# Embedding gathers issued with at most one still to land, in a DLRM tower kernel

## The edit

POOL gets two semaphores that its gathers count up in turn, in place of one for each part. Before it issues gather k it waits until gather k-2 has landed. Those who need a part (TensorE's `turn_part`, SyncE's loads of K) wait on both semaphores for all the gathers up to that part. The counter `issued`, POOL's nop that raised it, and TensorE's wait on it in `block_u` go. Parts 3 to 6 of the first tile are turned one block later, ahead of blocks 7, 11, 17 and 22.

```diff
-OWED = 5
+FLYING = 2
+
+def landed(t, pairs, k):
+    return 16 * ((t * FIELDS + 2 * pairs + FLYING - 1 - k) // FLYING)
...
-def gathers_due(at):
-    return sum(gather_at(t, f) <= at for t in range(1, TILES) for f in range(FIELDS))
...
-FIRST_TURN_AT = {0: 0, 2: 1, 4: 2, 6: 3, 10: 4, 16: 5, 21: 6}
+FIRST_TURN_AT = {0: 0, 2: 1, 4: 2, 7: 3, 11: 4, 17: 5, 22: 6}
...
-        first_gathered = [sem(f"first_gathered{p}") for p in range(len(FIRST_PARTS))]
-        gathered = [[sem(f"gathered{b}_{p}") for p in range(len(PARTS))] for b in range(EMBS)]
+        gathered = [sem(f"gathered{k}") for k in range(FLYING)]
-        issued = sem("issued")
...
                 for f in range(FIELDS):
-                    parts = PARTS if t else FIRST_PARTS
-                    part = next(p for p, (_, stop) in enumerate(parts) if f < 2 * stop)
-                    arrived = gathered[t % EMBS][part] if t else first_gathered[part]
+                    k = t * FIELDS + f
+                    if k >= FLYING:
+                        pool.wait_ge(gathered[k % FLYING], 16 * (k // FLYING))
...
                     nc.gpsimd.indirect_dma_start(
                         emb[t % EMBS][:, f * EMBED:(f + 1) * EMBED], None, tables[f],
                         bass.IndirectOffsetOnAxis(ap=ids_sb[:, t, f:f + 1], axis=0),
-                    ).then_inc(arrived, 16)
-                    if t > 0:
-                        pool.nop().then_inc(issued, 1)
+                    ).then_inc(gathered[k % FLYING], 16)
...
-                        first, last = FIRST_PARTS[p]
-                        sp.wait_ge(first_gathered[p], 16 * 2 * (last - first))
+                        for k, arrived in enumerate(gathered):
+                            sp.wait_ge(arrived, landed(0, FIRST_PARTS[p][1], k))
...
             def turn_part(t, part):
...
+                first, stop = (PARTS if t else FIRST_PARTS)[part]
+                for k, arrived in enumerate(gathered):
+                    pe.wait_ge(arrived, landed(t, stop, k))
...
             def block_u(t, n):
-                due = gathers_due(t * NB + n - OWED)
-                if due > gathers_due(t * NB + n - OWED - 1):
-                    pe.wait_ge(issued, due)
```

## The computation

```python
e = jnp.stack([tbl_0[ids[:, 0]], ..., tbl_31[ids[:, 31]]], axis=1)   # (1024, 32, 64)
p, q = e[:, ROW_IDX], e[:, COL_IDX]                                  # 496 pairs
z = jnp.einsum('bne,hne,bnh->bn', p, kernel, q)
h = jnp.concatenate([z, dense_ctx], axis=1)
h = jnp.maximum(h @ W_top1 + b_top1, 0.0)
h = jnp.maximum(h @ W_top2 + b_top2, 0.0)
y = h @ W_top3
```

## Baseline

| | before |
|---|---|
| time, median of 3 runs | 409.22 us (408.84 to 409.5) |
| the profiled execution: its own time, its span | 410.12 us, 408.3 us |
| busy PE / DVE / ACT / POOL | 378.3 / 360.2 / 317.0 / 242.4 us |
| PE busy in 0-10, 10-20, ..., 60-70 us | 0, 4.67, 6.35, 8.04, 8.25, 8.59, 9.33 us |
| PE busy in each 50 us from 80 to 380 us | 49.56 us |
| DVE busy in each 50 us from 80 to 380 us | 47.8 to 48.2 us |
| first turn on PE; tile 1's first turn | 14.12 us; 65.68 us |
| gather, issue to landing, median of 256 | 2.4 us |
| PE (and its weight loads) waiting for POOL's issues | 2.7 us up to 75 us, 5.6 us after |
| share of the 16 DMA engines in 10-60 us; in 80-330 us | 0.54 to 0.85; 0.12 |

### One profiled run, no edit

How to read it: one execution, slowest core, us unless ns; L and a number is a source line. 1 busy time by engine, 2 the same in 40 slices (tenths; PEclk the granted TensorE clock), 3 DMA queues, 4 the chain that set the end, 5 groups by cost and what they waited for, 6 DMA issues and landing times.

```text
span 408.3 us, 13543 instructions
## 1 busy us (share of the span) xinstructions
PE 378.3 (93%) x4528; PEld 275.5 (67%) x4528; DVE 360.2 (88%) x479; ACT 317.0 (78%) x2887; POOL 242.4 (59%) x260
## 2 busy tenths in 40 slices
PE   0467889999999999999999999999999999999997
PEld 0244666687676877577775877678776876678766
DVE  0257999999999999999999999999999999999981
ACT  1156786699859997699949997699968998599972
POOL 5777777777745777467745777557745777510000
PEclk9967999999999999999999999999999999999999
DMA  3577671111101111111101111101110111000000
GB/s 87 180 228 237 220 208 30 28 28 29 29 17 24 28 28 27 21 22 28 28 18 22 27 31 26 24 21 27 28 23 18 27 30 32 16 11 2 2 3 0
DMA packets 14565, 19.53 MB, mean 48 GB/s; under 512 B 7192, under 2 KB 7840, under 8 KB 14496
## 3 DMA queue, kind: packets, MB, share of 16 engines
q0 software_dynamic: 8192, 8.40, 9.6%
q1 hardware_dynamic: 6304, 10.27, 7.9%
HBM read 18.65 MB, written 0.00 MB: 46 GB/s over the span
## 4 chain that ended last, share of the span: by engine, by line
PE 83%; DVE 6%; POOL 5%; issue 3%; DMA 3%; ACT 0%; POOLq 0%
PE u_ps L510 27%; PE u_ps L517 26%; PE side_ps L532 14%; PE side_ps L566 7%; POOL emb L299 5%; PE side_ps L575 3%; DVE prod_t L421 3%; PE u_ps L491 3%; DMA emb<-tbl,ids_sb 2%; DVE prod_s L434 2%; PE u_ps L593 1%; PE side_ps L585 1%; PE side_ps L558 1%; PE u_ps L607 0%; DVE h L444 0%
## 5 line engine op out<-in xcount | busy, mean ns | idle before, releaser
L342 ACT ACTIVATE prod_s<-prod_s 128x64 f32<-128x64 f32 x1408 | 297.4, 402 | 80.8 <-DVE prod_s L434 80.1
L299 POOL DMA_INDIRECT emb<-tbl,ids_sb x256 | 242.2, 946 | 116.2 <-issue 56.1
L342 ACT ACTIVATION_READ_ACCUMULATOR prod_s<-prod_s 128x1 f32 x1408 | 279.8, 316 | 0.0
L434 DVE TENSOR_TENSOR prod_s<-u_ps,emb 128x640 f32<-128x640 f32 (+4 forms) x192 | 157.3, 859 | 16.6 <-PE u_ps L517 16.6
L510 PEld LDWEIGHTS u_ps<-emb_t,k_sb 64*128 64x128 f32 x2048 | 130.0, 189 | 45.7 <-issue 22.7
L421 DVE TENSOR_TENSOR prod_t<-u_ps,emb_t 128x1024 f32<-128x1024 f32 x128 | 154.7, 1214 | 5.4 <-PE u_ps L510 5.3
L517 PE MATMUL u_ps<-k_sb,emb_t 64*128 64x512 f32 (+4 forms) x768 | 141.3, 485 | 2.5 <-DVE emb_t L408 1.3
L510 PE MATMUL u_ps<-emb_t,k_sb 64*128 64x128 f32 x2048 | 137.2, 277 | 6.2 <-DVE prod_t L421 3.1
L517 PEld LDWEIGHTS u_ps<-k_sb,emb_t 64*128 64x128 f32 x768 | 61.0, 194 | 25.9 <-issue 14.6
L532 PE MATMUL side_ps<-prod_t,pick_sb 128*32 128x256 f32 x1024 | 63.3, 382 | 0.0
L444 DVE TENSOR_REDUCE h<-prod_s 128x4 f32<-128x256 f32 x128 | 52.2, 408 | 0.0
(11 more groups left out here) (23 smaller groups left out, 33.4 us busy)
## 6 DMA issues: line engine op xcount, KB each, us to landing
k_sb<-k_pairs SPq DMA_DIRECT2D x16, 512.0 KB, 4.6
emb<-tbl,ids_sb POOLq DMA_INDIRECT x256, 2.4
w_sb<-w SPq DMA_DIRECT2D x1, 1024.0 KB
w_sb<-w SPq DMA_DIRECT2D x1, 512.0 KB
h<-dense SPq DMA_DIRECT2D x8, 8.0 KB
out<-y_row SPq DMA_DIRECT2D x8, 0.5 KB
ids_sb<-ids SPq DMA_DIRECT2D x1, 112.0 KB, 2.4
id_sb<-ident SPq DMA_DIRECT2D x1, 64.0 KB, 2.3
```

Of the source, the lines that this page charges most:

```text
L299: nc.gpsimd.indirect_dma_start(emb[t % EMBS][:, f * EMBED:(f + 1) * EMBED], None, tables[f], bass.IndirectOffsetOnAxis(ap=ids_sb[:, t, f:f ...
L342: done = nc.scalar.activation(slot, slot, ACT.Copy, accum_out=acc_ps[:, t % 2, column:column + 1])
L434: done = nc.vector.tensor_tensor(product[:, :, cols], u[:, :, cols], low.unsqueeze(1).to_broadcast([P, HALVES, w * EMBED]), ALU.mult)
```

## A guess before measuring

Gathers set the pace up to 65.6 us; at 1.33 us, 1.6 us beside K loads, then 1.33 us, gather 47 starts at about 73 us, 10 us later. With perhaps 0.5 us back: 418.5 us, range 412.0 to 424.5 us.

## Measured

The edit cost 8.5% of the run time.

The changed kernel takes 444.28 us (median; 439.9 to 447.09) against 408.93 us before: 1.0845 times as long, 95% interval 1.0815 to 1.0875. The profiled execution has a span of 443.4 us against 408.3 us, 35.1 us more. The predicted range ended at 424.5 us.

What follows compares the result with a forecast made beforehand.

Steps and rivals of the forecast that it cites:

- What delays this landing delays the end.: At tile 1's first turn: TensorE, over 99% busy from there, starts once gather 47 lands, 4.03 us after its start.
- The pace beside K loads, 1.6 us a gather: First tile, while K loads run: 1.6 to 1.9 us each; some 29 gathers at 1.6 us reach number 37 at about 60 us.
- The pace when nothing else moves, 1.33 us a gather: Alone, a gather lands in 2.4 us, so 1.33 us each: eight at the start and ten up to number 47.
- Nothing more is lost: After tile 1's turn: 32 gathers need about 43 us of a 45 us tile, and POOL waited 49 us for PE.
- The removed issue wait gives back 0.5 us: Dropping the issue wait was claimed to give back perhaps 0.5 us.
- The moved turns cannot help at tile 1's turn.: First tile's parts turned a block later fit the slower landings but cannot help at tile 1's turn; no size given.
- The strongest way to the other side: Landings below 2.2 us even beside K loads keep POOL at 1.25 us: about 407.5 us; chance of faster 0.09.

## Looking back

### Why the prediction was wrong

The main cause of the measured 35 us (444.28 against 408.93 us): POOL, made to wait for the gather two earlier, stopped whenever a transfer of K or of the weights held that gather up, and its 48th gather (number 47), on which tile 1's first turn on TensorE waits, started 30.48 us later (92.09 against 61.61 us). With the first 48 gathers issued without that wait, and counted by part as before, the changed kernel took 411.36 us instead of 444.28 us. Counting by part is not the cure: with the shared semaphores kept and up to three gathers still to land, it took 415.97 us.

- *"What delays this landing delays the end."* This was right. Of the span's 35.1 us, 28.95 us are there when TensorE begins tile 1's first turn, and none came back.
- *The pace beside K loads, 1.6 us a gather, from medians of 3.0 and 3.5 us to landing.* This is the step that failed, and it is one of size. The prediction had gather 37 at 60 us; it started at 78.66 us: 29 gathers from gather 8 at 14.69 us took 63.97 us, 2.2 us each. Part of the miss is in the sum itself, which took the lower end of its own 1.6 to 1.9 us; at 1.9 us the forecast would have been about 427 us, still 17 us short. The rest is the median, the wrong number for a chain that stands for every slow landing. The slow ones, about 5 us, were in the trace of before: one took 5.41 us and kept a turn of the first tile waiting for 1.10 us, but POOL went on issuing. With at most one other still to land, each stops POOL. Eight stops of 2.88 to 5.43 us cost 26.16 us more than ordinary gaps. Seven of them come four gathers apart, because the loads of K are released by the very part of four gathers that has just landed, so they meet the gathers issued next, and a late part delays the next loads in turn. With an eighth of the K traffic, the wait unchanged, gather 47 started at 72.93 us: 19.16 of the 30.48 us belong to K beside the wait. Of the other 11.32 us, 5.63 us are there at gather 36 (53.48 against 47.85 us), from the slower pace, and 5.69 us come behind it, where two stops of 2.45 and 2.75 us stand beside the loads of the weights.
- *The pace when nothing else moves, 1.33 us a gather.* Right behind the loads: gathers 37 to 47 of the changed kernel took 13.43 us, 1.34 us each. With little K traffic it was 1.41 us over 36 gathers, and in the later tiles 1.49 us. The kernel before needs 1.25 us.
- *"Nothing more is lost" after the turn, since 32 gathers need 43 us of a tile.* Wrong by 6.1 us. First, the turn found TensorE after 14.45 us idle, and the same work up to the next turn took 16.99 us instead of 15.15 us. The granted clock, full in every window from 40 to 380 us in the kernel before, was 0.50 of full speed from 85 to 97.5 us: that is the lower of its two levels, 1.2 GHz. The turn's transposes took 1.12 us instead of 0.71 us and the eight matmuls behind them 2.27 us instead of 1.20 us. Second, 32 gathers took 47.73 us on average, not 43 us, and a tile takes 46.53 us. POOL's waits for TensorE, 49 us in the kernel before, were the slack. It was used up: gathers that may go from a tile's block 16 on started just ahead of the turn behind block 27, and the turns of tiles 4, 6 and 7 waited 1.03, 0.72 and 2.35 us. With up to three gathers still to land, the later tiles took 46.54 us and lost nothing.
- *The removed issue wait gives back 0.5 us.* Not seen: a tile whose turn did not wait takes 46.53 us after the change and 46.55 us before.
- *The moved turns cannot help at tile 1's turn.* They were no cost either: alone they gave 408.71 us against 408.97 us, within the noise.
- *The strongest way to the other side, landings below 2.2 us with fewer gathers out,* did not happen: even with an eighth of K, POOL stood 20.1 us for landings at 36 of the gathers up to 73 us.

On the quiet landing the Trainium skill helps: its page "DMA: Bandwidth & Descriptors", section "Anatomy of one DMA — SWDGE (gpsimd) path", gives about 2.0 us of fixed time for a DMA issued from GpSimd, most of it completion, and says that a wait stands on the issuing sequencer while the DMA engines only work off their queues. The median of 2.4 us in the kernel before, counted from the start of POOL's instruction, is near it, and POOL's idle rows are such waits. The same page, in "Queues, rings and completion order", has each DMA engine take turns between the queues packet by packet. One might expect from this that a gather passes beside a long load with little delay; here a gather that met loads of K took about 5.0 us instead of 2.4 us.

What stays open: why some landings in the quiet later tiles are slow enough for stops of up to 2.3 us. The trace has a candidate, the transfers of 16 KB on the queue that it calls "instruction" (number, MB, share of the 16 engines, from 100 to 395 us):

```profile
q8 instruction: 29, 0.48, 0.7%
```

From 100 us on POOL stands for over 1 us before 24 gathers, and in 22 of these stops such a transfer starts while the gather that is waited for is under way. The 24 stops add up to 37.9 us, against 0.3 to 0.4 us for an ordinary one. They coincide; no run isolated this.

### What to carry to other kernels

A bound on the transfers in flight turns a queue's latency into the issuer's pace. Count the slow landings of the stretch one by one, each with the stop that it causes, instead of taking their median, and ask which other transfers start just then: if those are released by the same landings, the slow case comes back with every part. A slow landing divided by the number allowed in flight is only a rough guide: here 5.0 us gives 2.5 us a gather for two, where 2.2 us were measured, and 1.25 us, no loss at all, for four, where tile 1's first turn still came 4.63 us late. Before bounding, find the consumer with no slack: here it was TensorE's wait of 0.60 us for the last of 48 gathers, which passed nearly every microsecond on to the end. Four in flight instead of two cut the loss from 35 to 7 us.

### What the runs showed of the hardware that was not expected

A 32 KB gather caught by the three 512 KB loads that the first part releases on another queue took about 5.0 us to land instead of 2.4 us, about as long as the loads (median 4.5 us); the waiting gathers do not slip past them. TensorE came back slow after being idle: after 14.45 us without work at the changed kernel's turn, 9.57 us with an eighth of K, and 5.61 us with four in flight, the sixteen transposes of the turn took 1.11 to 1.12 us instead of 0.71 us. The granted clock was 0.54, 0.51 and 0.71 in the 10 us window around or right behind the restart, against 1.00 in the kernel before, and the stretch to the next turn took 16.99, 17.12 and 17.36 us instead of 15.15 us.
